# Gated-scan attention plus quantized FFN on eight cores: x stored after the first gelus, constants waited for separately, output step moved between the norms for ten tiles

**Profiler page.** One profiled execution on the slowest core, in us unless ns is written; L12 is line 12 of the kernel. 1 busy time (PEld: TensorE's weight loads), 2 busy tenths in 40 slices (PEclk: granted clock), 3 DMA queues, 4 the chain that ended last, 5 costly groups with the idle time before them and its releaser, 6 DMA issues.

```text
span 1334.2 us, 20231 instructions; the slowest of 8 cores (1314.6 to 1334.2 us)
## 1 busy us (share of the span) xinstructions
PE 1272.7 (95%) x6148; PEld 569.9 (43%) x6148; DVE 1065.9 (80%) x1734; ACT 744.6 (56%) x1091; POOL 135.5 (10%) x230
## 2 busy tenths in 40 slices
PE   3889999999997799999999999999999999999998
PEld 2344444444443344444444444444444444444443
DVE  6776787778683989898888888888888888888764
ACT  3668677874755564555554555544555544555541
POOL 3030022101220000010000000000000000000000
PEclk9999999999998899999999999999999999999999
DMA  9999399935799554655445565446465456443335
GB/s 281 307 290 320 92 295 323 288 126 163 221 227 140 137 112 102 132 115 131 98 100 123 106 123 124 96 104 124 101 126 122 96 108 119 77 82 65 65 71 103
DMA packets 253404, 197.99 MB, mean 148 GB/s; under 512 B 211824, under 2 KB 220016, under 8 KB 253040
## 3 DMA queue, kind: packets, MB, share of 16 engines
q0 software_dynamic: 32096, 117.46, 32.4%
q1 hardware_dynamic: 221056, 78.97, 29.5%
q10 hardware_dynamic: 144, 0.26, 0.1%
HBM read 105.96 MB, written 41.42 MB: 110 GB/s over the span
## 4 chain that ended last, share of the span: by engine, by line
PE 78%; DVE 9%; DMA 5%; DVEq 4%; issue 3%; ACT 1%; POOL 0%; ACTq 0%; SPq 0%; POOLq 0%
PE pp L893 29%; PE p L923 29%; PE pa L630 16%; DMA bl<-ln2b 2%; DMA w2f<-wq 2%; DVEq L459 2%; PE pp L889 1%; DVE u L758 1%; DVEq L360 1%; PE pp L914 1%; DVE ks L457 1%; DVE u L736 1%; PE pt L592 1%; DVE ta L762 1%; DMA xb<-x 0%
## 5 line engine op out<-in xcount | busy, mean ns | idle before, releaser
L893 PE MATMUL pp<-w1t,xf 128*128 128x512 fp8e4 x2048 | 458.9, 383 | 0.0
L923 PE MATMUL p<-w2f,qx2f 128*128 128x512 fp8e4 x1920 | 419.3, 379 | 0.9 <-DVE outf L788 0.9
L825 ACT ACTIVATE h<-pp,st_d 128x1024 bf16<-128x1024 f32 x128 | 142.4, 1113 | 383.0 <-PE pp L893 383.0
L630 PE MATMUL pa<-xrf,wqt 128*128 128x512 bf16 x1536 | 339.7, 381 | 6.6 <-DVE ks L457 3.8
L893 PEld LDWEIGHTS pp<-w1t,xf 128*128 128x128 bf16 x2048 | 196.5, 98 | 245.9 <-issue 22.6
L923 PEld LDWEIGHTS p<-w2f,qx2f 128*128 128x128 bf16 x1920 | 187.8, 98 | 227.7 <-issue 1.4
L630 PEld LDWEIGHTS pa<-xrf,wqt 128*128 128x128 bf16 x1536 | 149.5, 98 | 183.6 <-issue 11.7
L736 DVE SCALAR_TENSOR_TENSOR u<-h,ta,g 128x1024 f32<-128x1024 bf16 x128 | 155.9, 1280 | 22.2 <-DMA bl<-ln2b 11.5
L842 ACT ACTIVATE qx2o<-u,cst,st_s 128x1024 f16<-128x1024 f32 x128 | 148.0, 1226 | 31.4 <-DVEq L768 31.4
L834 ACT ACTIVATE sqj<-h 128x1024 bf16<-128x1024 bf16 x128 | 135.2, 1057 | 19.2 <-ACT h L825 0.9
L758 DVE SCALAR_TENSOR_TENSOR u<-u,ta,bl 128x4096 f32<-128x4096 f32 x32 | 143.5, 4485 | 2.4
(11 more groups left out here) (121 smaller groups left out, 900.4 us busy)
## 6 DMA issues: line engine op xcount, KB each, us to landing
wst<-w POOLq DMA_DIRECT2D x44, 512.0 KB, 6.6
xb<-x SPq DMA_DIRECT2D x36, 512.0 KB, 8.7
w2f<-w POOLq DMA_DIRECT2D x32, 512.0 KB, 12.6
out<-xb POOLq DMA_DIRECT2D x31, 512.0 KB, 6.7
out<-outf POOLq DMA_DIRECT2D x31, 512.0 KB, 6.0
xb<-x POOLq DMA_DIRECT2D x28, 512.0 KB, 3.8
at_scr<-atb SPq DMA_DIRECT2D x16, 512.0 KB, 7.4
u<-w POOLq DMA_DIRECT2D x14, 512.0 KB, 8.3
```

The costliest lines, as they stand in the source:

```text
L630: mm = t.matmul(PS[3 * (s % 2) + q][:, :], WQT[:, 3 * j + q, c, :], XRF[:, i % 2, c, :], start=(c == 0), stop=(c == 7))
L825: sc.activation(H1[:, r, 1024 * c:1024 * (c + 1)], PP[g % 3][:, :], ACT.Gelu, scale=ST_D1[:, n:n + 1], accum_out=GT[:, r, 0, c:c + 1]).the ...
L893: mm = t.matmul(o[h], XF1[:, r, k, :], W1T[:, k, 1024 * c + 512 * h:1024 * c + 512 * (h + 1)], start=False, stop=(k == 7))
L923: mm = t.matmul(P[:, 512 * h:512 * (h + 1)], QX2F[:, r, k, :], W2T[:, k, 512 * h:512 * (h + 1)], start=(k == 0), stop=(k == 31))
```

**Old kernel.**

- time, median of 3 runs: 1330.02 us (1325.88 to 1330.69)
- profiled execution: 1335.78 us, span of its slowest core (core 1) 1334.2 us
- spans of the cores 0 to 7: 1321.1, 1334.2, 1323.1, 1314.6, 1319.0, 1325.3, 1323.3, 1319.4 us
- busy on core 1: PE, DVE, ACT, POOL: 1272.7 (95%), 1065.9 (80%), 744.6 (56%), 135.5 us (10%)

**Reference program.**

```python
xn = layernorm(x)                          # no gain, no bias
# attention branch
q, kv, a = split(rmsnorm(xn) * gamma @ w_qkva.T)
a = sigmoid(a)
s[t] = a[t] * s[t-1] + kv[t]               # scan along the 4096 positions
attn = q * s
# FFN branch
h = layernorm(xn) * ln1_g + ln1_b
h = gelu(bitlinear(h, w1, b1))             # [4096, 4096] per core, exact gelu
h = layernorm(h) * ln2_g + ln2_b
f = bitlinear(h, w2, b2)
out = x + attn + f
# bitlinear(x, w, b): each row of x rounded to int8 steps by its own max |x|,
#                     w rounded to -1, 0, 1 steps by its mean |w|; then x @ w.T + b
```

**Change tried.**

- GpSimd issues the load of BL2 first and then waits until four gelus are done before it stores the x tiles 0 to 3. BL2 has a semaphore of its own, which `ln2(0)` waits for only ahead of its second step.
- `w2` rounding items of the slots from 48 on come behind a slot's product on VectorE, their signs one slot later; they are spread over 15 slots in place of 16.
- Two of the 24 blocks of `w_qkva` scaled on VectorE are scaled on ScalarE (14 and 10 in place of 16 and 8).
- ScalarE runs a one-element gelu ahead of the last attention output of stage A.
- For the tiles up to 10 `ln2` makes its first step in one instruction of 4096 in place of four of 1024. For the tiles 0 to 9 the quantized tile (`quant2`) comes behind the tile's own `ln2`, and for the tiles 1 to 9 in the order `ln2(n)`, `finish(n - 1)`, `ln1_scales(n + 3)`, `quant2(n)`. ScalarE's `act_r1` moves between the squares of a tile there.

```diff
@@ -66,10 +66,15 @@
         return 7 + j * 13 // 32
     if j < 96:
         return 22 + (j - 32) * 24 // 64
-    return 48 + (j - 96) // 2
+    return 48 + (j - 96) * 15 // 32
 
 
 SUM_SLOT = (20, 46)
+TURN = 10
+
+
+WQ_DVE = (0, 1, 3, 4, 6, 7, 9, 10, 12, 15, 16, 18, 21, 22)
+WQ_ACT = (2, 5, 8, 11, 13, 14, 17, 19, 20, 23)
 
 
 def build_program():
@@ -146,6 +151,7 @@
         s_xo = [SEM(f"s_xo{r}") for r in range(4)]
         s_acc = [SEM("s_acc0"), SEM("s_acc1")]
         s_g2l = SEM("s_g2l")
+        s_bl2 = SEM("s_bl2")
 
         W1T = SB("w1t", [128, 8, H], FP8)
         W2F = SB("w2f", [128, 8, D], F32)
@@ -256,28 +262,27 @@
                    + [W2F[:, b, :] for b in range(8)])
 
             def a_gpsimd(g):
+                def wait_wq(K):
+
+                    if K in WQ_DVE:
+                        g.wait_ge(s_wqd, WQ_DVE.index(K) + 1)
+                    else:
+                        g.wait_ge(s_wqa, WQ_ACT.index(K) + 1)
+
                 def load_w(h, c, b):
                     g.dma_start(buf[b], h[c, :, :]).then_inc(s_wl[b], 16)
 
                 g.wait_ge(s_xh[1], 16)
                 for c in range(NWQ):
                     if c >= 16:
-                        p = c - 16
-                        if p % 3 == 2:
-                            g.wait_ge(s_wqa, p // 3 + 1)
-                        else:
-                            g.wait_ge(s_wqd, 2 * (p // 3) + p % 3 + 1)
+                        wait_wq(c - 16)
                     load_w(wq_h, c, c % 16)
                 for c in range(32):
                     b = c % 16
                     if c >= 16:
                         g.wait_ge(s_wabs, c - 16 + 1)
                     else:
-                        p = 16 + c if c < 8 else c
-                        if p % 3 == 2:
-                            g.wait_ge(s_wqa, p // 3 + 1)
-                        else:
-                            g.wait_ge(s_wqd, 2 * (p // 3) + p % 3 + 1)
+                        wait_wq(16 + c if c < 8 else c)
                     load_w(w1_h, c, b)
 
                 def load_a(a):
@@ -437,7 +442,7 @@
                 for m in range(4):
                     norm(m)
                 v.wait_ge(s_kload, 48)
-                for K in (0, 1, 3, 4, 6, 7):
+                for K in WQ_DVE[0:6]:
                     wq_item(K)
                 for s in range(NSLOT):
                     i, j = divmod(s, 8)
@@ -448,7 +453,7 @@
                     if 1 <= i < NG - 1 and j == 6:
                         norm(m0 + 3)
                     for k in range(128):
-                        if job_slot(k) == s and job(k)[0] == "round":
+                        if k < 96 and job_slot(k) == s and job(k)[0] == "round":
                             round_item(k)
                     v.wait_ge(s_sig, s + 1)
                     v.wait_ge(s_mmk, s + 1)
@@ -462,18 +467,22 @@
                     v.wait_ge(s_mmq, s + 1)
                     v.tensor_tensor(KS[:, s % 2, :], PS[3 * (s % 2) + 2][:, :], KS[:, s % 2, :],
                                     A.mult).then_inc(s_mul, 1)
+                    for k in range(96, 128):
+                        if job_slot(k) == s:
+                            round_item(k)
                     if i == 0:
                         if j <= 3:
-                            wq_item(3 * j + 9)
-                            wq_item(3 * j + 10)
+                            for K in WQ_DVE[6:]:
+                                if K // 3 == j + 3:
+                                    wq_item(K)
                             stats_tile(m0 + j)
                         if j == 4:
                             stats_head(1)
                             stats_tail(1)
                             norm(m0)
                             norm(m0 + 1)
-                            wq_item(3 * j + 9)
-                            wq_item(3 * j + 10)
+                            wq_item(21)
+                            wq_item(22)
                     elif i + 1 < NG:
                         if j <= 1:
                             stats_tile(m0 + 2 * j)
@@ -519,9 +528,8 @@
                     sc.activation(ATB[:, f % 2, s % 4, :], KS[:, s % 2, :], ACT.Identity,
                                   bias=B2C[:, j:j + 1]).then_inc(s_atb, 1)
 
-                def wq_act(n):
-
-                    K = 3 * n + 2
+                def wq_act(K):
+
                     b = K % 16
                     sc.wait_ge(s_wl[b], 16 * (K // 16 + 1))
                     for c in range(8):
@@ -547,8 +555,8 @@
 
                 for m in range(4):
                     xr_out(m)
-                wq_act(0)
-                wq_act(1)
+                wq_act(2)
+                wq_act(5)
                 for s in range(NSLOT):
                     i, j = divmod(s, 8)
                     m0 = 4 * (i + 1)
@@ -569,15 +577,18 @@
                         xr_out(m0 + 2)
                         xr_out(m0 + 3)
                     if s <= 5:
-                        wq_act(s + 2)
+                        for K in WQ_ACT[2:]:
+                            if K // 3 == s + (3 if K % 3 == 1 else 2):
+                                wq_act(K)
                     for k in range(128):
-                        if job_slot(k) == s:
-                            if job(k)[0] == "sum":
+                        if job(k)[0] == "sum":
+                            if job_slot(k) == s:
                                 sum_item(k)
-                            else:
-                                sign_item(k)
+                        elif job_slot(k) + (1 if k >= 96 else 0) == s:
+                            sign_item(k)
                     if s == 59 or s == 60:
                         act_r1(sc, s - 59)
+                sc.activation(SCR[:, :], CST[:, 0:1], ACT.Gelu)
                 atb(NSLOT - 1)
 
             def a_tensor(t):
@@ -617,10 +628,10 @@
                         t.wait_ge(s_xe, 4 * (i + 1))
                     for q in range(3):
                         if i == 0:
-                            if q == 2:
-                                t.wait_ge(s_wqa, j + 1)
+                            if 3 * j + q in WQ_DVE:
+                                t.wait_ge(s_wqd, WQ_DVE.index(3 * j + q) + 1)
                             else:
-                                t.wait_ge(s_wqd, 2 * j + q + 1)
+                                t.wait_ge(s_wqa, WQ_ACT.index(3 * j + q) + 1)
                         if s >= 2:
                             t.wait_ge((s_sig, s_scan, s_mul)[q], s - 1)
                         for w in range(2):
@@ -666,10 +677,11 @@
                     g.wait_ge(s_xo[n % 4], 16 * (n // 4 + 1))
                     g.dma_start(rows(out_h, n), OUTF[:, n % 2, :], accum_op=A.add).then_inc(s_acc[n % 2], 16)
 
+                g.wait_ge(s_mmq, NSLOT)
+                g.dma_start(BL2[:, :], bl2_h[:, :]).then_inc(s_bl2, 16)
+                g.wait_ge(s_gel, 4)
                 for n in range(4):
                     store_x(n)
-                g.wait_ge(s_mmq, NSLOT)
-                g.dma_start(BL2[:, :], bl2_h[:, :]).then_inc(s_g2l, 16)
                 for n in (4, 5):
                     next_x(n)
                 for n in (4, 5):
@@ -727,15 +739,16 @@
                     v.drain()
                     v.scalar_tensor_tensor(TA[:, 4:5], TA[:, 2:3], TA[:, 2:3], TA[:, 3:4], A.mult, A.subtract)
                     if n == 0:
-                        v.wait_ge(s_g2l, 32)
+                        v.wait_ge(s_g2l, 16)
                         v.wait_ge(s_mmq, NSLOT)
-                    for c in range(4):
-                        e = slice(1024 * c, 1024 * (c + 1))
+                    parts = 4 if n > TURN else 1
+                    for c in range(parts):
+                        e = slice(H // parts * c, H // parts * (c + 1))
                         if n >= 1:
-                            v.wait_ge(s_r2, 4 * (n - 1) + c + 1)
+                            v.wait_ge(s_r2, 4 * (n - 1) + 4 // parts * (c + 1))
                         p = v.scalar_tensor_tensor(U2[:, e], H1[:, r, e], TA[:, 2:3], G2[:, e], A.subtract, A.mult)
                     p.then_inc(s_h1f, 1)
-                    if n >= 1:
+                    if n > TURN:
                         for c in range(4):
                             quant2(n - 1, c)
                     v.drain()
@@ -755,9 +768,11 @@
                         v.drain()
                         v.scalar_tensor_tensor(TA[:, 9:10], TA[:, 10:11], 1.5, TA[:, 9:10], A.subtract, A.mult)
                     v.drain()
+                    if n == 0:
+                        v.wait_ge(s_bl2, 16)
                     v.scalar_tensor_tensor(U2[:, :], U2[:, :], TA[:, 9:10], BL2[:, :], A.mult, A.add)
                     v.drain()
-                    if n >= 2:
+                    if n > TURN:
                         finish(n - 2)
                     v.reduce_max(TA[:, 11:12], U2[:, :], axis=AX, apply_absolute_value=True)
                     v.drain()
@@ -808,8 +823,16 @@
```

(12 more changed lines are left out.)

**Effect.** The edit hardly moved the run time (+0.32%).

The changed kernel takes 1334.21 us (median of 15 runs), the kernel before 1330.52 us in the same series. The ratio is 1.0032, 95% interval 1.0022 to 1.0043: 0.3% slower, about 4 us. (The comparisons leave out runs in which one die was slowed down; the medians of all runs contain some.)

The account below looks back on a forecast made before the run. TensorE was taken to bound the kernel except at the seam, where VectorE and DMA hold it back. Core 1, the worst, would fall about 19 us to 1315 us, the others landing near 1305 to 1317; range 1304 to 1325.

Parts of the forecast that it names:

- The stores of x hold BL2 and the transposes up, and the slowest core pays for it: Seam, core 1: BL2 queues behind four x stores; without that, the first product with w2 starts up to 19 us earlier.
- Core 1 falls by 19 us from 1334.2 us, and with it the time: Whole span: core 1, the worst, sets the end and falls by about 19 us, to 1315 us.
- the lowered clock on core 1: TensorE at the seam, 440 to 460 us: clock falls to 0.74, costing about 5 us more there.
- An ordinary core gains 8 to 10 us at the seam: Seam, 380 to 500 us: core 3 is idle only 7.7 us, so an ordinary core gains some 8 to 10 us.
- about 4 us: Seam: a wait of about 4 us of tile 2's gelu behind the first rounding should remain.
- The new order of the output step gives little by itself: Stage B's tiles: little gain by itself, as TensorE is already without gaps from tile 4 on.
- The strongest way to the other side: Finish ahead of quantization on VectorE: late transposes make TensorE wait some 2 us in ten tiles; about 1338 us; slower 0.05.
- 1 to 3 us from the gelu table and the moved blocks: Moved blocks of w_qkva and earlier gelu table: may give 1 to 3 us.

**Why the prediction was wrong.**

It forecast 1315 us, 15 us faster; the kernel took 1334.21 us, 0.3% slower than before. The main cause: two parts of the change that it priced at nothing, the new place of the `w2` rounds and the new order of the output step, cost 5.9 and 5.6 us (give or take 2 to 3 us each) and outweigh the gain of 7.2 us at the seam, the passage from stage A to stage B. With both put back, the kernel took 1323.06 us, 0.54% faster than before (0.36% to 0.71%); with the `w2` rounds alone put back 1328.7 us, with the output step alone put back 1327.77 us. Of the 19 us between the forecast and the measured ratio, 11.5 us are these two parts; the other 8 us are the seam's gain, which was forecast at 15 us and came to 7.2 us.

- *The stores of x hold BL2 and the transposes up, and the slowest core pays for it.* Right. With only the early gelu table and the moved blocks of `w_qkva` the kernel took 1330.82 us; with the later stores and the separate wait for BL2 as well, 1323.06 us. On core 1, the worst in the profile before, the way from the first product of stage B to the first product with `w2` fell from 67.0 to 49.7 us in the changed kernel; up to 19 us were forecast.

- *Core 1 falls by 19 us from 1334.2 us, and with it the time.* Too much was built on one execution. The profiled one took 1335.78 us, over 5 us more than the median of the timed runs, and which core is late changes from run to run. In the timed runs of the kernel before the slowest core lies 4 to 5 us above the median core (1328.6 against 1323.3 us in one series, 1327.6 against 1323.3 us in the other), so freeing the late core alone could give about that much. The forecast's 5 us for the lowered clock on core 1 were too many as well: the 32 products behind the wait took 9.95 us in place of 7.08, 2.9 us more.

- *An ordinary core gains 8 to 10 us at the seam.* Wrong; in the changed kernel the median core gained 3.5 us there (53.8 to 50.3 us). The step took the waits of the slowest core for those of all, and it did not fit the forecast's own numbers: core 3 was idle for 7.7 us in all, and 4 us of waiting for gelu were to remain, which leaves 3.7 us and what the lowered clock would give back. In the kernel before, VectorE waited for BL2 11.5 us on core 1 and 5.5 us on core 5, but 1.8 us or less on the other six. What TensorE waits for on an ordinary core is something else. Timeline of core 7, kernel before:

```profile
427.29 4.65 ACT L842 ACTIVATE qx2o<-u,cst,st_s 128x1024 f16<-128x1024 f32 x4 [4.06 <-DVEq L768]
433.23 1.10 ACT L825 ACTIVATE h<-pp,st_d 128x1024 bf16<-128x1024 f32 x1
434.56 0.62 PE L889 MATMUL pp<-b1r,xf 1*128 1x512 bf16 x4 [6.60 <-ACT h L825]
```

  ScalarE's program has tile 0's rounding ahead of tile 2's gelu; the rounding waits for VectorE's scales, the gelu for the rounding, TensorE for the gelu. That chain needs no slow DMA: core 3, which did not wait for BL2 at all, has it too, with 5.8 us. It leaves 6.2 us on every core when the later stores, the separate wait for BL2, the gelu table and the moved blocks are changed and nothing else, and 4.4 us in the changed kernel, where the forecast had "about 4 us".

- *The new order of the output step gives little by itself.* Wrong: it cost 5.6 us. The forecast looked at the tiles in the new order and not at the place where it ends. The new place holds for the tiles below 10 and the old one for those above, so no output step falls into tile 10 and the next one comes 46.3 us after the one before it, in place of 28.5; TensorE waits 3.6 us for it and 1.2 us for a gelu, and then runs 64 products in 13.97 to 15.66 us, by core, in place of 13.98. That makes 4.8 to 6.5 us; the 0.9 to 1.9 us of waiting for the first output step of the old order were saved. On the median core the 30 tiles took 4.6 us more than with the output step put back, and the stretch behind them 1.3 us more, whose cause is open; against that the new order brought the first product with `w2` 2.2 us forward. With the way back to the old order moved from tile 10 to tile 20, the wait of 3.6 us stood at 1023 us and none for the output step near 740 us, and the time was 1335.03 us, 1.6 us longer by the ratios, which is within the noise.

- *The `w2` rounds.* The forecast did not mention them; VectorE's work stayed the same. They cost 5.9 us, nearly all by their place: the rounds, which wait for weights from DRAM, came in front of the scales of the first norm, so VectorE stood still 2.43 + 1.29 us in one slot with work at hand, and stage B started 4.3 us later (396.5 us in place of 392.2). With the same rounds moved behind the scales, their number per slot and their later signs kept, stage B started at 391.4 us and the kernel took 1329.17 us, 4.9 us less than the changed kernel by the ratios.

- *The strongest way to the other side* was a loss of 2 us in each of ten tiles from late transposes, with the stores crowding tile 2's transpose, 1338 us. The side and nearly the size came true, but by luck. Tile 2's transpose took 1.29 us on seven cores and 1.30 us on one, against 1.30 to 14.49 us before. Late transposes in the ten tiles did come, but on three of eight cores and with 1.0 to 1.2 us, once each.

- *1 to 3 us from the gelu table and the moved blocks.* Right on the median core and not seen in the time: with those two alone the ratio was 1.0006 (0.9992 to 1.0021), while the median core took 1321.3 us against 1323.3 us before, as far as 8 runs against 12 can tell. The slowest core, held by BL2, hid the gain.

On the one point of shared DMA the Trainium skill (page "DMA: Bandwidth & Descriptors", section "Issuing engines are not separate DMA queues") says that transfers started by different engines end on the same 16 DMA engines and interleave. The traces agree: the transposes are issued by SyncE, the stores and BL2 by GpSimd, and moving the stores behind four gelus and BL2 ahead of them, with nothing else changed but the wait for BL2, took tile 2's transpose from 1.58 to 11.45 us on the eight cores to 1.29 to 1.31 us.

**What to carry to other kernels.**

When the metric is the slowest of many cores, read the wait that a change removes on several cores, not on the one that the profile shows; what a straggler waits for (11.5 us for BL2) may be next to nothing on the others, and what is left there (6 us behind ScalarE's order) is the bound that remains. On an engine that works in order, put work that waits for a load behind work that has its data: here the rounds in front of the scales brought 3.7 us of waiting in one slot, and moving them behind the scales made the kernel 4.9 us shorter. A change of order that holds for a part of the loop has to be priced at its end as well, where one tile gets its turn late. And a gain that every core has can stay out of the time until the late core is freed, as the 2 us of the gelu table and the moved blocks did.

**What was not expected of the hardware.**

- The same load in the same program lands very unevenly over the cores. In the kernel before, BL2 (1 MB) let VectorE of core 1 wait 11.5 us, of core 5 5.5 us, of cores 2 and 3 not at all; in the kernel with only the gelu table and the moved blocks it was cores 5 and 2 with 9.0 and 7.5 us. Which core is late changes. In that second kernel the slowest core lies 7.2 us above the median core (medians of the timed runs, 1328.5 and 1321.3 us), in the kernel before 4 to 5 us, and with the later stores and the separate wait for BL2 as well 3.0 us (1320.8 and 1317.8 us).
- A short wait of TensorE can cost more time behind it, and the same wait does not cost the same on every core. After the wait of 4.4 us at the seam, which all eight cores have, 32 products took 8.38 to 9.98 us in place of 7.08; on core 6, with 9.98 us, the granted clock between 440 and 460 us was 0.83 on average, a part of that stretch at 1.2 GHz. After the wait of 9.01 us on core 1 before, they took no longer, 9.95 us. After the wait of 3.6 us at the turn, 64 products took 15.28 to 15.66 us on five cores and lost nothing on three, of which this is one (core 0, changed kernel):

```profile
737.46 13.97 PE L948 MATMUL p<-w2f,qx2f 128*128 128x512 fp8e4 x64 [3.59 <-DVE outf L803]
```

  On core 6 the mean granted clock between 740 and 760 us was 0.91, on core 0 it was 1.00.
